# A graph network on one core: unrolled histogram loops, and row mending moved into the attention layer's block

## The diff under test

The two-chunk hardware loops of the histogram are written out on both engines, and a third pair of one-hot buffers is added (the room comes from a bitcast of a used tile). In the last chunk of attention the gathers of the first 20 tiles signal a semaphore of their own, products are done for 20 and then for 6 tiles, and the last scan and the copy behind it go in two parts. The tests for peers (`peer`, `no_peer`, `heir`, `is_last`) move into `relation_nodes`; the mending itself moves to the end of the attention layer's block, and `attention_nodes` waits for its scatter.

```diff
-        def pairs(eng, body, first, end):
-            with eng.Fori(first, end) as i:
+        def pairs(body, first, end):
+            for i in range(first, end):
                 body(i)
@@ TensorE, histogram
-                    for b in range(2):
-                        pe.wait_ge(s_hot, 4 * i + 2 * b + 2)
+                    for n in (2 * i, 2 * i + 1):
+                        b = n % 3
+                        pe.wait_ge(s_hot, 2 * n + 2)
@@ VectorE, histogram
-                    for b in range(2):
-                        wait(dve, s_counted, 2 * i + b - 1)
-                        onehots(k, hot, bass.ds(i * 2 * T + b * T, T), b)
+                    for n in (2 * i, 2 * i + 1):
+                        wait(dve, s_counted, n - 2)
+                        onehots(k, hot, bass.ds(n * T, T), n % 3)
@@ relation_nodes, VectorE, after goes_on and came_on
+                nc.vector.tensor_tensor(diag[:], bc(k.ident[:], 1, 3), bc(vals[:], 2, P), ALU.mult).then_inc(s_set, 1)
+                dve.wait_ge(s_node, done_pairs(R) + 1)
+                (peer, no_peer, heir, peer_later, later, is_last: as they stood in attention_nodes)
@@ attention_layer, GpSimd
-                                bass.IndirectOffsetOnAxis(ap=idx[b][:, t:t + 1], axis=0)).then_inc(s_got[b], 16)
+                                bass.IndirectOffsetOnAxis(ap=idx[b][:, t:t + 1], axis=0)).then_inc(s_most if at_end(i, b) and t < MOST else s_got[b], 16)
...
+                for b in range(2):
+                    pool.wait_ge(s_store[b], 16 * PAIRS)
+                pool.wait_ge(s_spare, 16)
+                nc.gpsimd.indirect_dma_start(
+                    fix[:], None, k.sums1, bass.IndirectOffsetOnAxis(ap=k.fix_at[:, 0:1], axis=0)).then_inc(s_fix, 16)
+                pool.wait_ge(s_fixed, 1)
+                nc.gpsimd.indirect_dma_start(
+                    k.sums1, bass.IndirectOffsetOnAxis(ap=k.fix_to[:, 0:1], axis=0), fixed[:], None).then_inc(k.s_mended, 16)
@@ attention_layer, ScalarE, finish
+                    if at_end(i, b):
+                        nc.scalar.copy(packed[b][:, :, 0:D // 2], state[b][:, 0:D // 2, 1:T1].rearrange("p c t -> p t c"))
+                        act.wait_ge(s_state, n + 2)
+                        nc.scalar.copy(packed[b][:, :, D // 2:QW], state[b][:, D // 2:QW, 1:T1].rearrange("p c t -> p t c")).then_inc(s_packed, 1)
@@ attention_layer, VectorE, chunk
+                    if at_end(i, b):
+                        dve.wait_ge(s_most, 16 * MOST)
+                        products(0, MOST)
+                        c.mark(weighed(0, MOST))
+                        dve.wait_ge(s_got[b], SCATTERED * i + 16 * (T - MOST))
+                        products(MOST, T)
...
+                    if at_end(i, b):
+                        c.wait()
+                        scanned(0, D // 2).then_inc(s_state, 1)
+                        added(NH // 2, NH).then_inc(s_used, 1)
+                        dve.wait_ge(s_used, n + 1)
+                        scanned(D // 2, QW).then_inc(s_state, 1)
@@ attention_layer, VectorE, at the end: the rest of the mending, from tail1 to fixed
@@ attention_nodes, GpSimd (its mending, with fix and fixed, is gone)
-                pool.wait_ge(s_sent, 16)
+                pool.wait_ge(k.s_mended, 16)
```

More of the change, by code:

```diff
@@ L64 @@
 LEAD = 12
+MOST = 20
 COLS = -(-NT // P)
@@ L180, in front @@
         src_i, dst_i, typ_i, tmp_i = (tile(n, [P, NT], I32) for n in ("src_i", "dst_i", "typ_i", "tmp_i"))
+        k.lo_hot.append(tile("lo_hot2", [P, P, T], BF16))
+        k.hi_hot.append(tile("hi_hot2", [P, HI, T], BF16))
         iota_i = tile("iota_i", [P, P], I32)
@@ L203, in front @@
         zeros = tile("zeros", [P, P], BF16)
-        turned = [tile(f"turned{a}", [P, COLS, P], BF16) for a in range(3)]
+        turned = [tile(f"turned{a}", [P, COLS, P], BF16) for a in range(2)]
+        turned.append(tmp_i[:, 0:COLS * P // 2].bitcast(BF16).rearrange("p (j c) -> p j c", c=P))
         p_turned = [[bank(f"p_turned{a}{b}", BF16) for b in range(2)] for a in range(3)]
@@ L361, in _ @@
                 nc.tensor.matmul(counts[:, 0:HI], zeros[:], zeros[:, 0:HI], start=True, stop=False)
-                pairs(pe, body, 0, STEP_A)
+                pairs(body, 0, STEP_A)
                 body(STEP_A)
@@ L1125, in relation_nodes @@
         mean, std = tile("mean1", [P, HI]), tile("std1", [P, HI])
+        vals = tile("vals", [P, 3])
+        diag = tile("diag", [P, 3, P])
+        peer_later = tile("peer_later", [P, P])
+        later = tile("later_n", [P, 1])
         p_in = [[bank(f"p_in_n{a}{b}") for b in range(2)] for a in range(2)]
@@ L1219, in _ @@
                     nodes(r)
+                pe.wait_ge(s_set, 3)
+                nc.tensor.matmul(p_out[0][:, 0:3 * P], k.ones[:], diag[:].rearrange("p v k -> p (v k)"), start=True, stop=True).then_inc(s_node, 1)
             @block.scalar
@@ L1309, in _ @@
                 c.wait()
+                c.mark(nc.vector.tensor_copy(vals[:, 0:1], k.last_row[:]))
+                c.mark(nc.vector.tensor_copy(vals[:, 1:2], k.goes_on[:]))
+                c.then(nc.vector.tensor_copy(vals[:, 2:3], k.first_row[:]))
+                nc.vector.tensor_tensor(diag[:], bc(k.ident[:], 1, 3), bc(vals[:], 2, P), ALU.mult).then_inc(s_set, 1)
+                dve.wait_ge(s_node, done_pairs(R) + 1)
+                rows = p_out[0]
+                c.then(nc.vector.tensor_scalar(k.peer[:], rows[:, 0:P], k.last_row[:], None, ALU.is_equal))
+                c.then(nc.vector.tensor_tensor(k.peer[:], k.peer[:], rows[:, P:2 * P], ALU.mult))
+                c.mark(nc.vector.tensor_scalar(k.no_peer[:], k.peer[:], -1.0, FAR, ALU.add, ALU.mult))
+                c.mark(nc.vector.scalar_tensor_tensor(k.heir[:], rows[:, 2 * P:3 * P], k.last_row[:], k.less[:], ALU.is_equal, ALU.mult))
+                c.then(nc.vector.tensor_tensor(peer_later[:], k.peer[:], k.less[:], ALU.mult))
+                c.then(nc.vector.tensor_reduce(later[:], peer_later[:], AX.X, ALU.add))
+                c.then(nc.vector.tensor_scalar(k.is_last[:], later[:], 0.0, None, ALU.is_equal))
                 dve.wait_ge(k.s_attr0, 16)
-                nc.vector.tensor_copy(k.idx0[:], k.attr0[:, :, DST]).then_inc(k.s_idx0, 1)
+                c.then(nc.vector.tensor_copy(k.idx0[:], k.attr0[:, :, DST]))
                 k.steps = c.n
@@ L1351, in attention_layer @@
         half = tile("half", [P, 1])
+        W = SW + 1
+        fix, fixed = tile("fix", [P, SW]), tile("fixed", [P, SW])
+        top_m, shrink, new_top = tile("top_m", [P, NH]), tile("shrink", [P, NH]), tile("new_top", [P, NH])
+        later = tile("later", [P, 1])
+        pay, part = tile("pay", [P, W]), tile("part_m", [P, W])
+        factor_m = tile("factor_m", [P, 2, NH])
+        in_prod = prod[:].rearrange("p t d -> p (t d)")
+        diag = in_prod[:, 0:NH * P].rearrange("p (h k) -> p h k", h=NH)
+        peer_top = in_prod[:, NH * P:2 * NH * P].rearrange("p (h k) -> p h k", h=NH)
         p_a, p_z = bank("p_a"), bank("p_z")
@@ L1360, in attention_layer @@
                                     "s_state", "s_packed", "s_dve", "s_act", "s_carry", "s_rows", "s_same", "s_mend", "s_spare"))
+        s_made, s_bc, s_exp_in, s_exp_out, s_part, s_fix, s_fixed, s_most = (
+            sem(n + "_a") for n in ("s_made", "s_bc", "s_exp_in", "s_exp_out", "s_part", "s_fix", "s_fixed", "s_most"))
         s_at, s_at_copied, s_z, s_z_read, s_soft, s_ssp, s_net, s_net_copied, s_w, s_flat = (sem(n + "_a") for n in ("s_at", "s_at_copied", "s_z", "s_z_read", "s_soft", "s_ssp", "s_net", "s_net_copied", "s_w", "s_flat"))
@@ L1441, in _ @@
                 each(body)
+                pe.wait_ge(s_made, 1)
+                nc.tensor.matmul(p_a[:], k.ones[:], diag.rearrange("p h k -> p (h k)"), start=True, stop=True).then_inc(s_bc, 1)
+                pe.wait_ge(s_made, 2)
+                nc.tensor.matmul(p_z[:, 0:W], k.heir[:], pay[:], start=True, stop=True).then_inc(s_part, 1)
             @block.scalar
@@ L1500, in finish @@
                         marks(n + 1, i + b, 1 - b)
-                    nc.scalar.copy(packed[b][:, :, 0:QW], state[b][:, :, 1:T1].rearrange("p c t -> p t c")).then_inc(s_packed, 1)
-                    if not at_end(i, b):
+                    if at_end(i, b):
+                        nc.scalar.copy(packed[b][:, :, 0:D // 2], state[b][:, 0:D // 2, 1:T1].rearrange("p c t -> p t c"))
+                        act.wait_ge(s_state, n + 2)
+                        nc.scalar.copy(packed[b][:, :, D // 2:QW], state[b][:, D // 2:QW, 1:T1].rearrange("p c t -> p t c")).then_inc(s_packed, 1)
+                    else:
+                        nc.scalar.copy(packed[b][:, :, 0:QW], state[b][:, :, 1:T1].rearrange("p c t -> p t c")).then_inc(s_packed, 1)
                         networks_end(n + 1)
@@ L1532, in _ @@
                 each(body)
-                for b in range(2):
-                    act.wait_ge(s_store[b], 16 * PAIRS)
+                act.wait_ge(s_exp_in, 1)
```

(127 more changed lines are left out.)

33 lines of the change are left out of this document (15 added, 18 removed).

## What the kernel has to compute

```python
h = relu(layernorm(x))
x = x + tanh(segment_sum(sigmoid([h[src], rel] @ att_w + b) * h[dst], src) @ W_w.T + W_b)
h = relu(layernorm(x))
W_k, W_v = lin(ssp(lin(edge_attr))), lin(ssp(lin(edge_attr)))   # 16 wide each
qk    = sum(queries[row] * lin(W_k[:, None] * keys[col]), -1)   # 4 heads
alpha = exp(qk - segment_max(qk)) / segment_sum(exp(qk - segment_max(qk)))
aggr  = segment_sum(alpha * lin(W_v[:, None] * values[col]), row)
x = x + lin(ssp(lin(h, cen_w) + aggr), out_w)
```

## Baseline

| | |
|---|---|
| median of 3 runs | 4949.2 us |
| the profiled execution | 4949.68 us, its span 4948.0 us |
| granted clock of TensorE, mean | 0.533 of full speed |
| busy: VectorE, GpSimd, TensorE, ScalarE | 3843.8, 3258.7, 2697.9, 2601.6 us |
| histogram matmuls end, `front` | about 210 us |
| last chunk of attention: last key gathers land | about 4822.8 us |
| a store `sums<-packed_a`, median from issue to landing | 3.8 us |
| first gather of `attention_nodes` for the output | 4863.59 us |

### One profiled run, no edit

One profiled execution on the slowest core, in us unless ns is written; L12 is line 12 of the kernel. 1 busy time (PEld: TensorE's weight loads), 2 busy tenths in 40 slices (PEclk: granted clock), 3 DMA queues, 4 the chain that ended last, 5 costly groups with the idle time before them and its releaser, 6 DMA issues. The chain is left out here.

```text
span 4948.0 us, 70654 instructions
## 1 busy us (share of the span) xinstructions
PE 2697.9 (55%) x21110; PEld 1687.3 (34%) x21110; DVE 3843.8 (78%) x9123; ACT 2601.6 (53%) x5276; POOL 3258.7 (66%) x3388
## 2 busy tenths in 40 slices
PE   7777766676667666762988433333333333333333
PEld 7644444444444444442888211111111111111113
DVE  8999988898888888883998367666676666766664
ACT  4166666566656665661222455555555555555552
POOL 0057777777777777777300677777777777777774
PEclk9555555555555555555776655555555555555556
DMA  5222222222222222224875544444444444444431
GB/s 59 65 80 88 88 87 81 85 88 87 84 81 88 87 84 81 88 72 98 175 154 103 111 119 118 127 127 128 117 119 128 128 128 119 121 123 127 128 94 36
DMA packets 691470, 507.85 MB, mean 103 GB/s; under 512 B 588445, under 2 KB 605213, under 8 KB 691108
## 3 DMA queue, kind: packets, MB, share of 16 engines
q1 hardware_dynamic: 573012, 246.99, 20.9%
q0 software_dynamic: 108736, 196.93, 13.2%
q10 hardware_dynamic: 9360, 59.56, 3.0%
HBM read 289.96 MB, written 213.26 MB: 102 GB/s over the span
## 5 line engine op out<-in xcount | busy, mean ns | idle before, releaser
L625 POOL DMA_INDIRECT records<-rec,place x1612 | 1550.9, 962 | 747.9 <-issue 465.9
L1409 POOL DMA_INDIRECT got_a<-kv_table,idx_a x1612 | 1525.0, 946 | 496.2 <-issue 489.2
L861 DVE SCALAR_TENSOR_TENSOR same_before<-p_src,src_f,before 128x128 bf16<-128x128 f32 x1612 | 775.0, 536 | 0.0
L1575 DVE TENSOR_TENSOR prod<-got_a,wide 128x1664 f32<-128x1664 f32 x62 | 117.1, 1888 | 586.3 <-DMA got_a<-kv_table,idx_a 586.3
L668 PE MATMUL p_src<-fields,select 3*128 3x512 bf16 x434 | 248.3, 572 | 561.9 <-DVE same_before L861 561.4
L1430 PE MATMUL p_z<-attr_t,w_t 128*128 128x512 f32 x248 | 219.0, 987 | 603.6 <-ACT soft L1474 603.6
L1434 PE MATMUL p_a<-relu,w_t 128*128 128x512 f32 x248 | 228.9, 1027 | 503.4 <-DVE relu L1559 315.6
L643 PE MATMUL p_look<-table_low,lo_hot_t 128*128 128x98 bf16 x1612 | 410.2, 281 | 0.0
L643 PE MATMUL p_look<-table_rest,lo_hot_t 128*128 128x98 bf16 x1612 | 409.7, 280 | 0.0
L643 PE MATMUL p_look<-table,lo_hot_t 128*128 128x98 bf16 x1612 | 402.3, 278 | 0.0
L731 ACT ACTIVATE h_gated<-p_h,gate_s 128x64 f32<-128x64 f32 x1586 | 372.3, 315 | 40.7 <-ACT gate_s L725 1.7
(11 more groups left out here) (372 smaller groups left out, 8183.4 us busy)
## 6 DMA issues: line engine op xcount, KB each, us to landing
sums<-packed_a ACTq DMA_DIRECT2D x62, 936.0 KB, 3.8
q_starts<-zero_q SPq DMA_DIRECT2D x62, 884.0 KB
rec_r<-records SPq DMA_DIRECT2D x124, 442.0 KB, 5.2
qin<-q_starts SPq DMA_DIRECT2D x62, 884.0 KB, 6.8
attr_a<-records SPq DMA_DIRECT2D x62, 442.0 KB, 4.9
records<-rec,place POOLq DMA_INDIRECT x1612
got_a<-kv_table,idx_a POOLq DMA_INDIRECT x1612
stage<-in_edge_attr SPq DMA_DIRECT2D x61, 416.0 KB, 3.8
```

What stands on the lines that cost most here:

```text
L625: nc.gpsimd.indirect_dma_start(k.records, bass.IndirectOffsetOnAxis(ap=place[b][:, t:t + 1], axis=0), rec[b][:, t, :], None).then_inc(s_se ...
L861: last = v.scalar_tensor_tensor(same_before[:, first:first + j + 1, :].rearrange("p g e -> p (g e)"), p_src[:, 0:(j + 1) * P], k.src_f[:, ...
L1409: nc.gpsimd.indirect_dma_start(got[b][:, t, :], None, k.kv_table, bass.IndirectOffsetOnAxis(ap=idx[b][:, t:t + 1], axis=0)).then_inc(s_got ...
```

## On the chip

Change in run time: -0.44%.

The changed kernel takes 4927.6 us (median of 5 runs, 4925.5 to 4928.2) against 4949.1 us (5 runs): 21.5 us less, a ratio of 0.9956 with a 95% interval of 0.9944 to 0.9968. The span of the profiled execution falls from 4948.0 to 4925.9 us, by 22.1.

The account below looks back on a forecast made before the run. The prediction took the changed stretches as serial, VectorE pacing the histogram, so most savings reach the end: 8.5 us (histogram) + 13.8 (end) = 22.3 us less, making 4927 us, range 4918 to 4938.

Parts of the forecast that it names:

- 8.5 for the histogram: Histogram: a third buffer lets VectorE run on, with TensorE's own rate just behind VectorE's; a gain of 8.5 us.
- 13.8 for the end: End of attention: the output's gathers begin at 4849.8 instead of 4863.59, 13.8 us earlier, the last chunk's 6.0 included.
- Last chunk, forecast 6.0 earlier for the store: Last chunk of attention: products gain 4.3 us and the copy 1.7; the store goes out at 4837.3 instead of 4843.36.
- its 1.7: Copy behind the last scan: 3.67 us shrinks to its second part, 36 of 68 columns or 1.9, gaining 1.7.
- the four terms: Behind the last store, in series: store landing 3.8 us, gather of `fix` 3.0 plus 0.4, `new_top` to scatter 2.3, scatter 3.0.
- the scatter's own term: Mending, last in the series: 3.0 us for the scatter before the output's gathers begin.
- The tests moved to the relation nodes: Peer tests in the relation nodes: they end while GpSimd still scatters there, and cost nothing.
- the forecast's rival: Histogram instruction fetching: 13 packets stalling TensorE 3.8 us each cost 49 us, giving 4976 us; slower by over 0.2%: chance 0.03.

## Review

### Why the time came out where it was forecast, and which steps missed

**The cause.** The change takes 21.5 us off 4949.1. 11.7 of them come from the histogram at the start (the sort block begins at 202.95 us instead of 214.61), 4.8 from the split of the last chunk of attention and 4.6 from moving the mending (the merging of rows that cross from one partition to the next) beside the last store; stretches that the change leaves alone give 1.1 in the two traces, which is within what they differ by from run to run. The forecast was 22.3 us, 8.5 for the histogram and 13.8 for the end. The total came within 1 us, but that is luck: the histogram gave 3.2 us more than forecast and the end 4.4 us less.

**Histogram, forecast 8.5, measured 11.7.** The mechanism was right: VectorE had to wait for the matmuls of two chunks back, and a third pair of buffers takes the wait away. Its idle time there fell from 10.7 to 1.6 us. With the loops written out but two buffers the lead was 3.1 us; with the third buffer as well it was 11.7 to 12.3. So 8.5 to 9.2 us are the buffer's: about 2.4 of them the stall where TensorE does 39 transposes in the middle of the histogram (3.89 us before, 1.53 after), the rest 0.22 us a pair of chunks (5.29 to 5.07). The term that was left out is the 3.1 us of the hardware loops themselves. A pair's period is 5.40 us with them and 5.29 without; in the trace before, no idle time bears their name, and the wait of 0.24 us a turn that it puts down to the matmuls stood for both. By the Trainium skill (Advanced Engine Details and Errata, Control Flow Timing) a compare-and-branch takes about 108 ns; the 0.10 us a turn measured here agrees with that.

**Last chunk, forecast 6.0 earlier for the store, measured 4.8.** Products for the first 20 of 26 tiles were to be done when the last gather landed, so that 1.3 of 5.7 us would be left, a gain of 4.3; it was 3.4. The three product operations were done in time: they began at 4805.23, when the networks' transposes for that chunk were finished, and ended at 4809.8, some 0.8 us before the last gather landed, if it took as long as in the kernel before (2.61 us from its issue, so 4810.6). But the change set a fourth operation behind them, the weighing of the values (`got_a<-got_a,p_w`, 1.49 us), which the forecast did not count. It held VectorE until 4811.2, 0.6 us beyond the landing, and it gained nothing: the addition that needs it waits for ScalarE's exponentials anyway, 1.79 us where it was 0.46 before. The second part of the products then took 1.75 us instead of 1.3 (three operations of 0.55 and their gaps). Cutting the additions and the scan in two cost 0.3 more, and the copy gave 1.6 of its 1.7. What was gained did reach the end in full: with the last chunk in one piece again, the store left 4.8 us later behind the last gather's issue, and the output gathers came at the same distance behind the store.

**Mending, forecast 12.5 us from the last store's issue to the first output gather, measured 15.6 (before 20.2).** What left the chain are the tests for peers and the matmuls, 10.8 us from the start of the last block to `new_top`; the gather of `fix` took their place. Three of the four terms held nearly: the gather of `fix` went out 4.4 us behind the store (forecast 4.2), took 2.5 (3.0), and the scatter followed 2.3 behind `new_top` (2.3). The step that failed is the scatter's own term, put at the 3.0 us from its issue to the first output gather that the kernel before has: 6.4 us lie there now. In the kernel before both stood in one block; now the end of a block lies between them, and the engines meet there only some 4.8 us after GpSimd has issued an indirect DMA. With the scatter moved to the other side of that meeting the distance from store to output gather fell from 15.6 to 13.7 us, and the gather of `fix` then delayed the meeting in the same way. With GpSimd waiting for the scatter's landing before the block's end it grew to 17.1, so it is not the landing that is awaited. With GpSimd made a late comer in the front, where it issues no DMA, there was no such delay: it was released at 200.4 us, and the sort block began at 202.3. What GpSimd does in that time, no run shows. The kernel before has the same distance at the start of the attention layer's block, and it could have been read there (its timeline):

```profile
2799.02 0.96 POOL L1178 DMA_INDIRECT q_init<-q_table,first_i  x1 [0.30 <-issue]
...
2805.19 0.94 POOL L1409 DMA_INDIRECT got_a<-kv_table,idx_a  x1 [5.21 <-POOLq L1144]
```

**The tests moved to the relation nodes cost nothing that shows,** as forecast: in the changed kernel VectorE is done with them at 2766.6 us and then idle for 24.5 us, while GpSimd still issues its DMAs. The stretch from the start of the sort block to the last key gather, 4605.6 us before and 4605.0 after, agrees, but it varies by 14 us from run to run.

**Fetching instructions did not hurt.** By the forecast's rival, written-out loops would have cost 49 us if TensorE stood still for each of 13 packets more. The instruction queue brought 10 more (171 to 181), as the kernel before has one pair of chunks of each loop in its code already, and TensorE's idle time in front of the histogram's matmuls fell from 43.3 to 35.3 us, all of it put down to the one-hots. With the loops written out and nothing else changed the queue had the same 181 packets, and the front ended 3.1 us earlier, not later. The packets are 16 KB each (2.97 MB in 181). The Trainium skill (Advanced Engine Details and Errata, ISA Cache) gives cache lines of 16 KB for 256 instructions; the trace agrees with the 16 KB, and no run here shows the count.

### What to carry to other kernels

Where a producer and a consumer have nearly the same rate (here VectorE takes 2.54 us a chunk, TensorE 2.36 for its weight loads and 0.17 before it starts), two buffers lose a little every second turn and most of a long interruption of the consumer. The idle time in front of the producer's first instruction, with the consumer as its releaser, is a rough measure of what a third buffer brings and can hold other costs: the 10.7 us here stood for 3.1 of loops and at least 8.5 of buffers. Before moving work across a block's end, look up in the same trace what that end costs, above all behind GpSimd's DMAs, and price it as a term of its own. Work set before a wait pays only as far as its engine finishes it before the wait ends, and only if what it shortens is what the next step waits for.

### What the runs showed of the hardware

- Where GpSimd came last to the end of a block with an indirect DMA as its last work, the next block's first GpSimd instruction came 5.2 to 5.4 us after the end of that issue (5.21 at the start of the attention layer before the change, 5.44 after it at the start of the last block, 5.29 with the scatter moved), and 6.88 when GpSimd first waited for the landing. At the end of the front, where GpSimd issues no DMA, the next block began about 0.3 us after VectorE's last instruction ended.
- The histogram's matmuls of 49 columns, each with a weight load of 128, keep the same pace within a chunk at both levels of TensorE's clock: 26 weight loads take 2.37 us at 60 to 100 us, where the granted clock is 1.00 (2.4 GHz), and 2.36 us at 185 to 195 us, where it is 0.50 (1.2 GHz). The timeline of the changed kernel shows one of each:

```profile
60.20 2.37 PEld L362 LDWEIGHTS counts<-hi_hot,lo_hot 128*128 128x128 bf16 x26 [0.17 <-DVE hi_hot L502]
...
188.28 2.36 PEld L362 LDWEIGHTS counts<-hi_hot,lo_hot 128*128 128x128 bf16 x26 [0.17 <-DVE hi_hot L502]
```
